# Twelve input loads and six seam stores issued by GpSimd in place of SyncE

## The chip, the core and the metric

The kernel runs on one core of a Trainium2 chip. The metric is the device time of the whole kernel in microseconds, from the first to the last instruction and what lies around them. Before the change it is 2427.23 us, the median of 3 runs (2426.54 to 2429.44).

## What is computed

The input x is 4 images of 32 channels of 128 x 128 pixels. Four layers follow each other; each adds to x a function of the group norm of x (16 groups of 2 channels):

```
x = x + L0(gn(x))   # 15x15 Gabor filters (24 pairs) on every channel, magnitude, transpose,
                    # 1x1 mix of 32*24 channels to 32, instance norm
x = x + L1(gn(x))   # 5x5 convolution with reflected border (written as an FFT product)
x = x + L2(gn(x))   # 3x3 depthwise filters made from the pooled image by a small MLP
x = x + L3(gn(x))   # Hartley transform, 16x16 modes mixed over channels, inverse transform
```

The Gabor layer L0 holds some 2000 of the 2430 us and the change lies within it. Per channel and filter it is `mag = sqrt(re**2 + im**2)` of two 15x15 convolutions, and then `y = w1 @ mag + b1`. The group norm that opens the layer needs the mean and variance of each image.

## The kernel before, in words

**Bodies.** L0 is cut into 256 bodies of two channels each: 4 images, 4 groups of image rows (NQ), 16 bodies a group (CQ). Body t, on TensorE (`body`, matmuls at L1584 to L1628), is an even pass over the plane x, difference and direct passes over the planes d, and a mix into `py`. ScalarE seeds PSUM banks (L830), squares the sums (L835 to L842) and takes roots (L847). VectorE adds the squares (`powers`, L1122), copies the mix weights of the next body (`w1x`, L1139), and splits the magnitude into two halves of 16 bits (L1128, L1130). The copy at L1139 raises the semaphore `w1x_ready`; a memset ahead of body 0 has raised it once already, so that after body t's copy it stands at t + 2.

**Patches.** TensorE reads `patch`, which has two buffers, one for even and one for odd bodies. SyncE's queue fills it: `patches(b, q, cp, buf)` issues four loads of `planes_x` (L484), four of `planes_d` (L489) and a large one of `planes_d` (L492). The first four wait until body n-2 has finished its even passes, the others until it has finished its difference passes (`conv_done`). The planes are DRAM copies of the normalised image and of its column differences. For image 0 they are stored by SyncE's queue too, in pieces (`plane_out`, L449), between the patches of its first bodies: the first block of rows, then the second block, and then the seams, which are those rows of the first block that the second row group reads. `seam(i, SEAM, BLOCK[0][1], half_out[1])` is the larger part of a seam; six of these (two planes_x, four planes_d, 544 KB each) raise `half_out[1]`. SyncE waits for `half_out[1]` before the patches of row group 2, body 32.

**Images 1 to 3.** Their raw input, 12 parts of 512 KB (four an image), is loaded into `X` by SyncE's queue, one part behind the patches of each of the bodies 16 to 27 (`later_input`, L507), and each raises `xt_in` of its image. VectorE needs the parts for the means and variances of these images. In row group 1 (bodies 16 to 31, run 1 of its program) it waits for all four parts of image 1 ahead of `powers(18)`, of image 2 ahead of `powers(22)`, of image 3 ahead of `powers(26)`, and behind each of the four bodies that follow it takes two `bn_stats` (L1174) of the image that has come:

```
for b in range(1, B):
    ve.wait_ge(xt_in[b - 1], 16 * NCH // 2)
    advance_pairs(g, 2 * b - 1, 2 * b + 1, two_sums)
```

**GpSimd.** It stages the second block of image 0 early (`stage(0, 1)`, paced by `w1x_ready` up to body 9), and then waits for `moments`, which VectorE raises when all statistics of images 1 to 3 are there (behind body 29). Then `gather(1, B - 1)` sends the moments through DRAM (L680, L683) with DMAs of GpSimd's own queue, the only ones that it issues in this kernel.

Of the kernel before, what the change touches and what calls it, by code (L numbers as in the profile page):

```python
# [36 lines left out]
B, C, H, W = 4, 32, 128, 128  # L37
P = 128
HR, WR = H // 2, W // 2
NPIX = HR * WR  # L40
# [7 lines left out]
ROW = 2 * PADW  # L48
PROWS = HR + 7
LEAD = 8  # L50
PLANE = 9728
DPL = 16
XPL = 8
# [4 lines left out]
CQ = C // 2  # L58
# [4 lines left out]
YH = HR // 2  # L63
BLOCK = ((0, 21), (21, YH))
ZROWS = 5
AREA = ZROWS + BLOCK[0][1]
AREA1 = YH - BLOCK[0][1] + ZROWS
NWID = W + 2
DWID = WR + 1
CHUNK = 512  # L70
NCH = NPIX // CHUNK
# [20 lines left out]
COPIES = 4  # L92
SEAM = 5
# [11 lines left out]
def build(nc, xt, xn, fw, w1, lw, v1, v2, w3, w3n, const, trig, rows_f, rows_i, out):  # L105
    es = ExitStack()
    with es:
# [312 lines left out]
        block = es.enter_context(nc.Block())  # L420


        @block.sync
        def _(sp):
            for h in range(4):
# [3 lines left out]
            sp.dma_start(fws.rearrange("p a g m -> p (a g m)"), fw).then_inc(fw_in, 16)  # L429
            sp.dma_start(wload[:, 0:CQ * UNITS * C], w1).then_inc(w1_in, 16)  # L430

            def plane_out(b, block, kind, r, yh, c0, c1, signal, a=0, z=None):

                r0, r1 = BLOCK[block][0] + a, BLOCK[block][1] if z is None else BLOCK[block][0] + z
                top = 3 + r if block == 0 and yh == 0 else 0
                bottom = 4 - r if block == 1 and yh == 1 else 0
                buf, row = (HL, kind * AREA + ZROWS + a - top) if block == 0 else (HL1, kind * AREA1)
                rows = top + r1 - r0 + bottom
                early = 4 if top and kind == 1 else 0
                n = early + rows * ROW + (12 if bottom else 0)  # L440
                first = LEAD + (YH * yh + r0 + 3 + r - top) * ROW + (4 if kind == 1 else 0) - early
                if kind == 0:
                    to = bass.AP(planes_x, (b * C + c0) * XPL * PLANE + r * COPIES * PLANE + first,
                                 [[XPL * PLANE, c1 - c0], [PLANE - 1, COPIES], [1, n]])
                else:
                    to = bass.AP(planes_d, (b * C + c0) * DPL * PLANE + ((kind - 1) * 2 + r) * COPIES * PLANE + first,
                                 [[DPL * PLANE, c1 - c0], [PLANE - 1, COPIES], [1, n]])
                src = buf[4 * c0 + 2 * yh + r:4 * c1:4, row * ROW - early:row * ROW - early + n]
                sp.dma_start(to, src.unsqueeze(1).broadcast_to([c1 - c0, COPIES, n])).then_inc(signal, 16)  # L449

            def seam(i, a, z, signal):

                plane_out(0, 0, i // 2, i % 2, 1, 0, C, signal, a, z)

            def half_planes(i, block, yh):

                plane_out(0, block, i // 2, i % 2, yh, 0, C, half_out[2 * yh])

            def chunk_out(n, i):

                plane_out(0, 0, i // 2, i % 2, 0, CHUNKS[n][0], CHUNKS[n][1], first_out[n])

            def all_out(b):
                for block in range(2):
# [3 lines left out]
            def kinds_out(b, body):  # L468

                for (block, kind), at in OUT_AT.items():  # L470
                    for i, u in enumerate(at):
                        if body == first_body(b) + stride(b) * u:
                            if i == 0:
                                sp.wait_ge(staged, staged_by(b, block, kind))
                            plane_out(b, block, kind, i % 2, i // 2, 0, C, planes_out[block][kind])

            def patches(b, q, cp, buf):

# [23 lines left out]
                sp.dma_start(xin[half][:, n * CHUNK:(n + 1) * CHUNK],  # L502
                             xn[:, half * NPIX + n * CHUNK:half * NPIX + (n + 1) * CHUNK]).then_inc(xn_in[half], 16)

            def later_input(n):

                sp.dma_start(X[:, NPIX + n * (2 * CHUNK):NPIX + (n + 1) * (2 * CHUNK)],  # L507
                             xt[:, NPIX + n * (2 * CHUNK):NPIX + (n + 1) * (2 * CHUNK)]).then_inc(xt_in[n // (NCH // 2)], 16)

            sp.wait_ge(zeros_set, 2)  # L510
            for i in range(6):
                if i % 2 == 0:
# [4 lines left out]
            for i in range(6):  # L517
# [2 lines left out]

            READY = {2: first_out[1:2], 4: first_out[2:3], 8: first_out[3:4], 12: first_out[4:5],
                     CQ: (half_out[0], half_out[3])}
            REST = (20, 23, 26, 28, 29, 30)
            for n in range(2, 2 * CQ):
                for signal in READY.get(n, ()):
                    sp.wait_ge(signal, 16 * 6)
                patches(0, n // CQ, n % CQ, n % 2)
                if 2 <= n < 4:
                    for i in range(3 * (n - 2), 3 * (n - 1)):
                        chunk_out(2, i)  # L530
                elif 4 <= n < 7:
                    for i in range(2):
                        chunk_out(3, (n - 4) * 2 + i)
                elif 7 <= n < 9:
                    for i in range(3):
                        chunk_out(4, (n - 7) * 3 + i)
                elif 9 <= n < 15:
                    if n % 2 == 1:
                        sp.wait_ge(staged, staged_by(0, 1, (n - 9) // 2))
                    half_planes(n - 9, 1, 0)  # L540
                    seam(n - 9, 0, SEAM, half_out[3])
                elif 16 <= n < 28:
                    later_input(n - 16)
                if n in REST:
                    seam(REST.index(n), SEAM, BLOCK[0][1], half_out[1])
                if n == CQ + 8:
                    sp.wait_ge(w1_split, 1)
                    sp.dma_start(wload[:, 0:K1 * P], lw).then_inc(lw_in, 16)
# [56 lines left out]
        def _(gp):  # L605
# [25 lines left out]
            def stage(b, block):  # L631

                r0, r1 = BLOCK[block]
                n = r1 - r0
                raw = X[:, b * NPIX + r0 * W:b * NPIX + r1 * W].rearrange("p (r w) -> p r w", w=W)

                def piece(kind, step, i):

                    body = first_body(b) + stride(b) * (PIECES[block, kind][step][1] + i)
                    gp.wait_ge(w1x_ready, body + 1)  # L640
                    return rows(n, PIECES[block, kind][step][0], i)

                def count(kind, step):
                    return PIECES[block, kind][step][0]

                even, odd = pairs[:, 0:n, :, 1], pairs[:, 0:n, :, 0]
                for kind, width in ((0, WR), (1, DWID), (2, WR)):
                    d = even[:, :, 0:WR] if kind == 0 else diff[:, 0:n, 0:width]
                    later = odd if kind == 1 else odd[:, :, 1:DWID]
                    hi, lo = area(kind, 0, block, width), area(kind, 1, block, width)  # L650
                    for i in range(count(kind, 0)):
                        a, z = piece(kind, 0, i)
                        if kind == 0:
                            link(nc.gpsimd.tensor_scalar(norm[:, a:z, 1:1 + W], raw[:, a:z, :], rstd[:, b:b + 1],
                                                         shift[:, b:b + 1], ALU.mult, ALU.add))
                        else:
                            link(nc.gpsimd.tensor_tensor(d[:, a:z, :], later[:, a:z, :], even[:, a:z, 0:width],
                                                         ALU.subtract))
                    if b > 1:
                        gp.wait_ge(planes_out[block][kind], 16 * 4 * (b - 1))  # L660
                    for i in range(count(kind, 1)):
                        a, z = piece(kind, 1, i)
                        link(nc.gpsimd.tensor_copy(hi[:, a:z, :], d[:, a:z, :]))
                    for i in range(count(kind, 2)):
                        a, z = piece(kind, 2, i)
                        last = nc.gpsimd.tensor_tensor(lo[:, a:z, :], d[:, a:z, :], hi[:, a:z, :], ALU.subtract)
                    last.then_inc(staged, 1)
                    gp.wait_ge(staged, staged_by(b, block, kind))

            def gather(j, n):  # L670

                gp.wait_ge(moments, j + 1)
                d = mom_d[j - 1]
                if j == 1:
                    to, src = [[2 * n, P], [1, 2 * n]], [[[16 * n, 16], [0, 8], [1, 16 * n]]]
                elif j == 2:
                    to, src = [[2 * n, 4], [8 * n, C], [1, 2 * n]], [[[0, 4], [8 * n, C], [1, 8 * n]]]
                else:
                    to, src = [[2 * n, 4], [8 * n, C], [1, 2 * n]], [[[0, 4], [16 * n, C // 2], [1, 16 * n]]] * 2
                nc.gpsimd.dma_start(bass.AP(d, 0, to), mom[:, 0:n, :].rearrange("p n s -> p (n s)")).then_inc(mom_out, 16)  # L680
                gp.wait_ge(mom_out, 16 * j)
                for e, ap in enumerate(src):
                    nc.gpsimd.dma_start(gath[e:P:len(src), 0:ap[-1][1]], bass.AP(d, 0, ap)).then_inc(sums_in[j - 1], 16)  # L683

            stage(0, 1)
            gather(1, B - 1)
            gp.wait_ge(wmax_ready, 2)
            nc.gpsimd.partition_all_reduce(wall[:, 1:2], wmax[:, 1:2], P, ABSMAX).then_inc(wall_ready, 1)
# [1409 lines left out]
```

## Time and profile before

| | |
|---|---|
| median of the runs | 2427.23 us |
| the profiled execution | 2432.42 us, its span 2430.2 us |
| TensorE busy, of the span | 2311.3 us (95%) |
| VectorE, ScalarE, GpSimd busy | 1822.4, 1625.2, 333.0 us |
| mean granted TensorE clock | 0.986 |
| DMA | 529.78 MB, mean 218 GB/s |
| SyncE's queue's share of the 16 DMA engines | 73.0% |

TensorE is busy nearly throughout, and the chain that ended last runs through it for 83% of the span. So what matters of another engine is only where TensorE waits for it, and an edit to the DMAs counts where a transfer's end is what the next step of TensorE waits for, directly or through another engine.

### The profile page before, as it was taken

Reading aid. Unit: us, or ns where it says so; the run is one execution under the profiler, and the core shown is the slowest. Engines: PE = TensorE matmul, PEld = TensorE weight load, DVE = VectorE, ACT = ScalarE, POOL = GpSimd, SP = SyncE. Lnnn points to the kernel's source line nnn. Section 1 sums busy time; section 2 is a strip of 40 time slices with the busy share of each in tenths; the row PEclk is TensorE's granted clock in tenths of the full one; section 3 lists DMA queues with packets and bytes.
Section 4 is the critical chain, followed back from the end, with each engine's and each line's share of the span. In section 5 each row is a group of like instructions: output and inputs, shape, how many; then the busy total and the mean of one; then the engine's idle time right before and its main releaser. Section 6 shows DMA issues by size and latency. Waiting matters only on the chain.

```text
span 2430.2 us, 180764 instructions
## 1 busy us (share of the span) xinstructions
PE 2311.3 (95%) x80428; PEld 1517.5 (62%) x80428; DVE 1822.4 (75%) x3287; ACT 1625.2 (67%) x2939; POOL 333.0 (14%) x249
## 2 busy tenths in 40 slices
PE   4899899999999999999999999999999999999876
PEld 2565566666666666666666666666666666575465
DVE  7667788877777777677777776767688886776778
ACT  3676677777777777777777777777777776122170
POOL 1100021110000000000000000000023233432304
PEclk9999999999999999999999999999999999999998
DMA  6799889997788888888888888998777773100123
GB/s 209 240 282 272 264 263 311 299 295 221 231 262 272 262 264 261 241 221 233 261 273 261 264 262 240 252 256 225 221 208 212 202 215 130 62 4 3 48 78 141
DMA packets 163015, 529.78 MB, mean 218 GB/s; under 512 B 40208, under 2 KB 41164, under 8 KB 162000
## 3 DMA queue, kind: packets, MB, share of 16 engines
q1 hardware_dynamic: 162672, 528.05, 73.0%
q8 instruction: 85, 1.39, 0.2%
q14 instruction: 34, 0.28, 0.0%
q0 software_dynamic: 224, 0.06, 0.0%
HBM read 460.14 MB, written 67.80 MB: 217 GB/s over the span
## 4 chain that ended last, share of the span: by engine, by line
PE 83%; DVE 7%; DMA 3%; SPq 3%; issue 2%; ACT 1%; DVEq 0%; ACTq 0%
PE pc L1599 25%; PE pc L1584 21%; PE py L1628 9%; PE pn L1615 7%; PE pw L1615 6%; PE pc L1707 4%; PE pc L1723 3%; PE py L1707 2%; PE pn L1586 2%; PE pw L1586 2%; DMA patch<-planes_d 1%; DMA X<-xt 1%; SPq L489 1%; DVE mhl L1128 1%; DVE mhl L1130 1%
## 5 line engine op out<-in xcount | busy, mean ns | idle before, releaser
L1599 PE MATMUL pc<-patch,fwx 64*32 64x512 f16 x24576 | 841.8, 378 | 20.6 <-ACT pc L830 11.6
L1122 DVE TENSOR_TENSOR sqr<-sqr,sqi 128x512 f32<-128x512 f32 x768 | 486.4, 688 | 414.9 <-ACT sqi L839 396.0
L1584 PE MATMUL pc<-patch,fwx 64*32 64x512 f16 x12288 | 731.0, 380 | 3.9 <-DMA patch<-planes_x 3.8
L1130 DVE TENSOR_TENSOR mhl<-mag,mhl 128x512 f16<-128x512 f32 x768 | 630.9, 822 | 26.3
L1599 PEld LDWEIGHTS pc<-patch,fwx 64*32 64x32 f16 x24576 | 451.3, 92 | 252.5 <-issue 38.4
L1584 PEld LDWEIGHTS pc<-patch,fwx 64*32 64x32 f16 x12288 | 417.1, 92 | 264.8 <-issue 55.2
L847 ACT ACTIVATE mag<-sqr 128x512 f32<-128x512 f32 x768 | 458.3, 631 | 24.0 <-DVE sqr L1122 23.8
L1615 PE MATMUL pn<-patch,fwx 64*32 64x512 f16 x6144 | 434.9, 380 | 0.4 <-issue 0.4
L1615 PE MATMUL pw<-patch,fwx 64*32 64x512 f16 x6144 | 434.4, 380 | 0.0
L1586 PE MATMUL pn<-patch,fwx 64*32 64x512 f16 x6144 | 391.1, 381 | 0.9 <-issue 0.9
L1586 PE MATMUL pw<-patch,fwx 64*32 64x512 f16 x6144 | 387.4, 378 | 0.0
L830 ACT ACTIVATE pc<-pc 128x512 f32<-128x512 f32 x512 | 299.4, 585 | 123.7 <-PE pn L1586 106.8
L1128 DVE CAST mhl<-mag 128x512 f16<-128x512 f32 x768 | 340.7, 444 | 44.6 <-ACT mag L847 44.5
L1628 PE MATMUL py<-mhl,w1x 64*32 64x512 f16 x9264 | 308.9, 376 | 11.0 <-DVE py L1156 6.6
L838 ACT ACTIVATE sqr<-pn 128x512 f32<-128x512 f32 x256 | 152.9, 597 | 233.3 <-PE pn L1615 233.3
L1628 PEld LDWEIGHTS py<-mhl,w1x 64*32 64x32 f16 x9264 | 177.2, 92 | 90.9 <-issue 33.4
L835 ACT ACTIVATE sqr<-pc 128x512 f32<-128x512 f32 x256 | 153.1, 598 | 117.0 <-PE pc L1599 117.0
L1615 PEld LDWEIGHTS pn<-patch,fwx 64*32 64x32 f16 x6144 | 178.6, 92 | 61.4 <-issue 2.4
L1615 PEld LDWEIGHTS pw<-patch,fwx 64*32 64x32 f16 x6144 | 178.3, 92 | 53.8 <-issue 1.6
L1586 PEld LDWEIGHTS pw<-patch,fwx 64*32 64x32 f16 x6144 | 193.1, 92 | 0.9
L1586 PEld LDWEIGHTS pn<-patch,fwx 64*32 64x32 f16 x6144 | 182.3, 92 | 0.5
L842 ACT ACTIVATE sqi<-pc 128x512 f32<-128x512 f32 x256 | 158.3, 618 | 0.0
(235 smaller groups left out, 2230.3 us busy)
## 6 DMA issues: line engine op xcount, KB each, us to landing
patch<-planes_x SPq DMA_DIRECT2D x1024, 136.5 KB, 4.3
patch<-planes_d SPq DMA_DIRECT2D x1024, 136.5 KB, 2.7
patch<-planes_d SPq DMA_DIRECT2D x256, 546.0 KB, 5.6
planes_d<-HL SPq DMA_DIRECT2D x12, 714.0 KB, 7.1
X<-xt SPq DMA_DIRECT2D x16, 512.0 KB, 7.5
out<-X SPq DMA_DIRECT2D x32, 256.0 KB, 2.6
planes_d<-HL SPq DMA_DIRECT2D x16, 374.0 KB, 6.3
planes_x<-HL SPq DMA_DIRECT2D x6, 714.0 KB, 7.3
```

The source lines that it names most:

```text
L830: nc.scalar.activation(odd_bank[ri], re_bank[ri], ACT.Identity).then_inc(seeded, 1)
L835: nc.scalar.activation(sqr[:, 0, :], re_bank[0], ACT.Square)
L842: nc.scalar.activation(sqi[:, 1, :], odd_bank[1], ACT.Square).then_inc(square_done, 1)
L847: nc.scalar.activation(mag[:, ORDER[i], :], sqr[:, ORDER[i], :], ACT.Sqrt).then_inc(mag_done, 1)
L1122: nc.vector.tensor_tensor(sqr[:, p, :], sqr[:, p, :], sqi[:, p, :], ALU.add).then_inc(power_done, 1)
L1128: nc.vector.tensor_copy(mhl[:, par, 0, ORDER[i], :], mag[:, ORDER[i], :]).then_inc(mag_hi, 1)
L1130: ins = nc.vector.tensor_tensor(mhl[:, par, 1, ORDER[i], :], mag[:, ORDER[i], :], mhl[:, par, 0, ORDER[i], :], ALU.subtract)
L1584: nc.tensor.matmul(quadrant(re_bank[ri], half, img), fwx[rows, buf, wt, 4 + 2 * kt + ri, :], moving, start=first, stop=kt == wt == 1)
L1586: last = nc.tensor.matmul(quadrant(c_bank[ri], half, 1 - img), fwx[rows, buf, wt, 8 + 2 * kt + ri, :], moving, start=first, stop=False)
L1599: last = nc.tensor.matmul(quadrant(bank, half, img), fwx[64 * t:64 * t + 64, buf, wt, 2 * kt + ri, :], window(buf, img, t, half, h, 4 * kt ...
L1615: last = nc.tensor.matmul(quadrant(c_bank[ri], half, 1 - img), fwx[64 * t:64 * t + 64, buf, wt, 12 + ri, :], window(buf, img, t, half, h, ...
L1628: last = nc.tensor.matmul(py[32 * phase:32 * phase + 32, half, :], w1x[rows, of, wt, unit, :], mhl[rows, of, h, tile, :], start=False, sto ...
```

## The change

The twelve loads and the six larger seams leave SyncE's queue. GpSimd issues them on its own queue, behind `stage(0, 1)` and ahead of `gather(1, B - 1)`, each behind a wait for `w1x_ready`; `plane_out` takes the queue as an argument and moves to the outer scope. What they transfer and which semaphores they raise stay.

```diff
+        def plane_out(queue, b, block, kind, r, yh, c0, c1, signal, a=0, z=None):
...
+            queue.dma_start(to, src.unsqueeze(1).broadcast_to([c1 - c0, COPIES, n])).then_inc(signal, 16)
...
-            def later_input(n):
-
-                sp.dma_start(X[:, NPIX + n * (2 * CHUNK):NPIX + (n + 1) * (2 * CHUNK)],
-                             xt[:, NPIX + n * (2 * CHUNK):NPIX + (n + 1) * (2 * CHUNK)]).then_inc(xt_in[n // (NCH // 2)], 16)
...
-            REST = (20, 23, 26, 28, 29, 30)
...
-                elif 16 <= n < 28:
-                    later_input(n - 16)
-                if n in REST:
-                    seam(REST.index(n), SEAM, BLOCK[0][1], half_out[1])
...
             stage(0, 1)
+
+            REST = (20, 23, 26, 28, 29, 30)
+            gp.wait_ge(first_staged, 3)
+            for n in range(16, 2 * CQ - 1):
+                gp.wait_ge(w1x_ready, n - 1)
+                if n < 28:
+                    part = slice(NPIX + (n - 16) * 2 * CHUNK, NPIX + (n - 15) * 2 * CHUNK)
+                    nc.gpsimd.dma_start(X[:, part], xt[:, part]).then_inc(xt_in[(n - 16) // (NCH // 2)], 16)
+                if n in REST:
+                    i = REST.index(n)
+                    plane_out(nc.gpsimd, 0, 0, i // 2, i % 2, 1, 0, C, half_out[1], SEAM, BLOCK[0][1])
             gather(1, B - 1)
```

On SyncE's queue, around the patches of body 24 (`conv_done` counts TensorE's passes, `lw` are the weights of the next layer), stood before:

```order
L492 DMA patch<-planes_d 128x1x2184
L507 DMA X<-xt 128x1024
L548 DMA wload<-lw 128x1152 [waits w1_split]
L484 DMA patch<-planes_x 32x1x2184 [waits conv_done]
L484 DMA patch<-planes_x 32x1x2184 x3
L489 DMA patch<-planes_d 32x1x2184 [waits conv_done]
```

and stands now:

```order
L492 DMA patch<-planes_d 128x1x2184
L538 DMA wload<-lw 128x1152 [waits w1_split]
L484 DMA patch<-planes_x 32x1x2184 [waits conv_done]
L484 DMA patch<-planes_x 32x1x2184 x3
L489 DMA patch<-planes_d 32x1x2184 [waits conv_done]
```

The load of `X` behind the patches of a body is gone; the store of a seam, which stood behind it at bodies 20, 23 and 26, and alone at 28, 29 and 30, is gone in the same way.

On GpSimd, from the last staging of image 0 to the first gather, stood before:

```order
L663 CAST HL<-wload 128x11x64 [waits w1x_ready,p_chain]
L666 TENSOR_TENSOR HL<-wload,HL 128x11x64 [waits w1x_ready,p_chain]
L680 DMA mom_d<-mom 128x6 [waits moments,staged]
L683 DMA gath<-mom_d 128x1x48 [waits mom_out]
L688 ISA
```

and stands now:

```order
L653 CAST HL<-wload 128x11x64 [waits w1x_ready,p_chain]
L656 TENSOR_TENSOR HL<-wload,HL 128x11x64 [waits w1x_ready,p_chain]
L683 DMA X<-xt 128x1024 [waits w1x_ready,first_staged,staged]
L683 DMA X<-xt 128x1024 [waits w1x_ready] x4
L440 DMA planes_x<-HL 32x4x2176
L683 DMA X<-xt 128x1024 [waits w1x_ready] x3
L440 DMA planes_x<-HL 32x4x2176
L683 DMA X<-xt 128x1024 [waits w1x_ready] x3
L440 DMA planes_d<-HL 32x4x2176
L683 DMA X<-xt 128x1024 [waits w1x_ready]
L440 DMA planes_d<-HL 32x4x2176 [waits w1x_ready] x3
L670 DMA mom_d<-mom 128x6 [waits moments]
```

Between the staging and the gather there are now 18 DMA issues, paced by `w1x_ready`: the load of n waits until that semaphore stands at n - 1.

## Rows read from the trace of the kernel before

**Rows 1.** Windows: busy us of each engine, clock, DMA share, GB/s

```profile
165.00:195.00 30.00, 30.00 (x1109) 19.06 (x1096) 22.61 (x43) 24.16 (x45) 0.00 (x0) 1.00 1.02 282
195.00:210.00 15.00, 11.03 (x312) 5.68 (x302) 6.31 (x12) 5.86 (x12) 0.00 (x0) 0.77 0.97 266
240.00:270.00 30.00, 28.04 (x1010) 18.37 (x992) 20.64 (x39) 19.42 (x37) 0.00 (x0) 1.00 1.03 296
270.00:285.00 15.00, 9.67 (x256) 5.08 (x264) 8.57 (x17) 7.01 (x14) 0.00 (x0) 0.77 0.59 181
...
560.00:630.00 70.00, 69.97 (x2544) 45.25 (x2536) 56.08 (x98) 54.11 (x102) 7.82 (x5) 1.00 0.77 222
```

**Rows 2.** Waits between 165 and 300 us: total, times, longest

```profile
DVE sqr L1122 <- DMA X<-xt: 18.8, 3, 9.0
...
PE pc L1599 <- ACT pc L830: 10.0, 3, 5.7
```

**Rows 3.** Timeline of VectorE: start, us, operation, idle before and its releaser

```profile
182.93 0.22 DVE L1139 COPY w1x<-w1hl 128x256 f16<-128x256 f16 x1
...
191.02 0.22 DVE L1139 COPY w1x<-w1hl 128x256 f16<-128x256 f16 x1
...
201.69 1.90 DVE L1122 TENSOR_TENSOR sqr<-sqr,sqi 128x512 f32<-128x512 f32 x3 [7.25 <-DMA X<-xt]
...
220.11 0.22 DVE L1139 COPY w1x<-w1hl 128x256 f16 x1
...
235.19 1.90 DVE L1122 TENSOR_TENSOR sqr<-sqr,sqi 128x512 f32<-128x512 f32 x3 [2.57 <-DMA X<-xt]
...
250.91 0.22 DVE L1139 COPY w1x<-w1hl 128x256 f16 x1
...
259.75 0.22 DVE L1139 COPY w1x<-w1hl 128x256 f16 x1
...
273.35 1.90 DVE L1122 TENSOR_TENSOR sqr<-sqr,sqi 128x512 f32<-128x512 f32 x3 [8.99 <-DMA X<-xt]
...
299.68 0.22 DVE L1139 COPY w1x<-w1hl 128x256 f16 x1
```

**Rows 4.** Chain that ended last, 170 to 300 us: start, us, piece

```profile
191.69 9.76 DMA X<-xt
...
228.85 6.11 DMA X<-xt
...
260.59 12.53 DMA X<-xt
```

**Rows 5.** Line L1139 between 1201 and 1500 us: count, ns, first and last start

```profile
L1139 DVE COPY w1x<-w1hl x39: 217/220/224, 1205.8 to 1493.9; 128x256 f16 x35, 128x256 f16<-128x256 f16 x4
```

**Rows 6.** Timeline of ScalarE, the squares of two bodies

```profile
195.66 0.59 ACT L839 ACTIVATE sqi<-pw 128x512 f32<-128x512 f32 x1
...
265.58 0.59 ACT L839 ACTIVATE sqi<-pw 128x512 f32<-128x512 f32 x1
```

**Rows 7.** Timeline of GpSimd, its first DMA issue

```profile
306.22 0.86 POOL L680 DMA_DIRECT2D mom_d<-mom  x1 [185.08 <-DVE mom L995]
```

**Rows 8.** Waits of SyncE's queue between 165 and 300 us

```profile
SPq L489 <- PE pc L1599: 31.8, 13, 9.9
```

**Rows 9.** DMA issues, whole span: count, KB each, us from issue to landing

```profile
X<-xt SPq DMA_DIRECT2D x16, 512.0 KB, 7.5
...
planes_d<-HL SPq DMA_DIRECT2D x4, 544.0 KB, 8.6
...
wload<-lw SPq DMA_DIRECT2D x1, 576.0 KB, 9.8
...
gath<-mom_d POOLq DMA_DIRECT2D x1, 24.0 KB, 6.4
```

**Rows 10.** DMA issues between 240 and 270 us, the large patch load

```profile
patch<-planes_d SPq DMA_DIRECT2D x4, 546.0 KB, 9.8
```

**Rows 11.** DMA issues between 560 and 630 us, the large patch load

```profile
patch<-planes_d SPq DMA_DIRECT2D x10, 546.0 KB, 5.4
```

More of the change, by code:

```diff
@@ L420, in build @@
         block = es.enter_context(nc.Block())
+        def plane_out(queue, b, block, kind, r, yh, c0, c1, signal, a=0, z=None):
+            r0, r1 = BLOCK[block][0] + a, BLOCK[block][1] if z is None else BLOCK[block][0] + z
+            top = 3 + r if block == 0 and yh == 0 else 0
+            bottom = 4 - r if block == 1 and yh == 1 else 0
+            buf, row = (HL, kind * AREA + ZROWS + a - top) if block == 0 else (HL1, kind * AREA1)
+            rows = top + r1 - r0 + bottom
+            early = 4 if top and kind == 1 else 0
+            n = early + rows * ROW + (12 if bottom else 0)
+            first = LEAD + (YH * yh + r0 + 3 + r - top) * ROW + (4 if kind == 1 else 0) - early
+            if kind == 0:
+                to = bass.AP(planes_x, (b * C + c0) * XPL * PLANE + r * COPIES * PLANE + first,
+                             [[XPL * PLANE, c1 - c0], [PLANE - 1, COPIES], [1, n]])
+            else:
+                to = bass.AP(planes_d, (b * C + c0) * DPL * PLANE + ((kind - 1) * 2 + r) * COPIES * PLANE + first,
+                             [[DPL * PLANE, c1 - c0], [PLANE - 1, COPIES], [1, n]])
+            src = buf[4 * c0 + 2 * yh + r:4 * c1:4, row * ROW - early:row * ROW - early + n]
+            queue.dma_start(to, src.unsqueeze(1).broadcast_to([c1 - c0, COPIES, n])).then_inc(signal, 16)
         @block.sync
@@ L430, in _ @@
             sp.dma_start(wload[:, 0:CQ * UNITS * C], w1).then_inc(w1_in, 16)
[L432 to L449, printed above, removed]
             def seam(i, a, z, signal):
-                plane_out(0, 0, i // 2, i % 2, 1, 0, C, signal, a, z)
+                plane_out(sp, 0, 0, i // 2, i % 2, 1, 0, C, signal, a, z)
             def half_planes(i, block, yh):
-                plane_out(0, block, i // 2, i % 2, yh, 0, C, half_out[2 * yh])
+                plane_out(sp, 0, block, i // 2, i % 2, yh, 0, C, half_out[2 * yh])
             def chunk_out(n, i):
-                plane_out(0, 0, i // 2, i % 2, 0, CHUNKS[n][0], CHUNKS[n][1], first_out[n])
+                plane_out(sp, 0, 0, i // 2, i % 2, 0, CHUNKS[n][0], CHUNKS[n][1], first_out[n])
             def all_out(b):
@@ L474, in kinds_out @@
                                 sp.wait_ge(staged, staged_by(b, block, kind))
-                            plane_out(b, block, kind, i % 2, i // 2, 0, C, planes_out[block][kind])
+                            plane_out(sp, b, block, kind, i % 2, i // 2, 0, C, planes_out[block][kind])
             def patches(b, q, cp, buf):
```

## The prediction

> **What bounds the kernel now.** I read first the table of stages by windows. The row for 560 to 630 us stands for the steady part of layer L0: 69.97 of 70 us of TensorE busy, the DMA engines at 0.77 with 222 GB/s. Before it two stretches stick out: 195 to 210 us with 312 matmuls and 270 to 285 us with 256, where 30 us at full pace (165 to 195) hold 1109. In both the granted clock falls to 0.77, that is, part of the stretch runs at 1.2 in place of 2.4 GHz, behind a gap in TensorE's work [rows 1]. The list of waits for 165 to 300 us gives the cause: VectorE waited three times, 18.8 us in all, for a load of `X` from `xt`, and TensorE waited 10.0 us for ScalarE's seed of a bank [rows 2]. The two are one chain: `powers` of bodies 18, 22 and 26 wait for the four input parts of images 1, 2 and 3; the roots wait for `powers`, the next seed stands behind the first root on ScalarE, and TensorE's difference pass waits for the seed. The timeline of VectorE shows the waits at 201.69, 235.19 and 273.35 us (7.25, 2.57 and 8.99 us idle) [rows 3], and the chain that ended last runs at just these places through the last load of each image: issued at 191.69, 228.85 and 260.59 us, landed 9.76, 6.11 and 12.53 us later [rows 4].
>
> What the stretch loses in all: 39 copies at L1139, one a body, start from 1205.8 to 1493.9 us, so a body takes 288.1 / 38 = 7.58 us in steady state [rows 5]. From body 17's copy (191.02) to body 29's (299.68) are 12 bodies in 108.66 us, where 12 x 7.58 = 90.96 would do: 17.7 us lost, the slow clock included. Of these the five bodies from 220.11 to 259.75, with the mild second wait, lose 39.64 - 37.9 = 1.7 us. The rest, 16.0 us, lies about the first and the third wait [rows 3].
>
> **When the loads would start.** SyncE issues load n behind the patches of body n, which wait for the difference passes of body n-2. GpSimd issues it once `w1x_ready` stands at n-1, which is the copy of body n-3. For the last part of image 1 (n = 19) that is body 16's copy, at 182.93 us in place of 191.69; for image 2 (n = 23) body 20's, 220.11 in place of 228.85; for image 3 (n = 27) body 24's, 250.91 in place of 260.59 [rows 3, 4]. So each load starts 8.7 to 9.7 us earlier, somewhat over a body. GpSimd is free for it: its first DMA at 306.22 us has 185.08 us of idle time before it, and took 0.86 us to issue [rows 7]. I take that for each of the 18.
>
> Are they early enough? VectorE can begin `powers` of body 18 when the square at L839 is there, 195.66 + 0.59 = 196.25 us, and of body 26 at 265.58 + 0.59 = 266.17 us [rows 6]; of body 22 at 235.19 - 2.57 = 232.62 us, when its own work was done. With the landings of before the loads end at 182.93 + 0.86 + 9.76 = 193.6, 220.11 + 0.86 + 6.11 = 227.1 and 250.91 + 0.86 + 12.53 = 264.3 us. Margins: 2.7, 5.5 and 1.9 us. All three waits go, and with the gaps the fall of the clock: 16.0 us at most, or up to 17.7 if the mild one also goes in full.
>
> **What is late next: the 16 DMA engines.** The bytes stay, and the pauses of TensorE in which the queues emptied (share 0.59 and 181 GB/s at 270 to 285 us) go. Undisturbed, patches take 222 GB/s [rows 1]. A load of 512 KB (0.524 MB) each body adds 0.524 / 7.58 us = 69, together 291 GB/s. Over the eight bodies 20 to 27 three seams of 544 KB and the weights `lw` of 576 KB come on top [rows 9], 2.26 MB in 60.6 us or 37 GB/s: 328 in all. With such a mix and the engines full the trace shows 296 GB/s (240 to 270 us) and 282 (165 to 195) [rows 1]. The shortfall is 32 x 60.6 us = 1.94 MB, 6.6 us of transfer, or by the lower rate 2.8 MB, 9.9 us. Part of that is covered, as patches are fetched ahead: the large patch load went from 5.4 to 9.8 us of landing time while TensorE lost those 1.7 us, so 4.4 us of lateness are carried free [rows 10, 11]. What is left is 2.2 to 5.5 us lost to late patches, against 1.7 before: 0.5 to 3.8 us more. I take the middle, 2.2, since both rows hold a part of that mix.
>
> The other edits cost nothing. SyncE's queue sheds 18 issues, but in this stretch it waits 31.8 us for TensorE at L489 [rows 8], so it was not late. The six seams start about a body earlier, and body 32's patches, which wait for them, come later than both. `gather` stands behind the new loop on GpSimd; the loop's last wait is body 27's copy and `moments` come behind body 29, so no one waits for it. No instruction is added on TensorE, VectorE or ScalarE.
>
> **A rule that speaks against it.** The row shows a GpSimd issue of 0.86 us [rows 7], and a load of only 24 KB on GpSimd's queue that landed after 6.4 us [rows 9]; VectorE worked on beside both. The Trainium skill (SBUF — State Buffer, the section on two separate sides) warns that a DMA issued from GpSimd has its descriptors written by GpSimd, which is locked out while VectorE runs certain fast copies; it gives 3.1 us in place of 0.62 for such a DMA. By that figure each load would land some 2.5 us later, and the third would miss its margin by 0.6 us; this is an estimate from that page. Its effect as worked out from rows is rival C.
>
> **Sum.** -16.0 + 2.2 = -13.8 us. The profiled execution took 2432.42 us, so the changed kernel would take 2418.6 under the profiler's conditions; that execution lies 5.2 us above the median of the runs, 2427.23, from which I take the difference: 2413.4 us. In the steady bodies behind it TensorE has no gap in which the gain could be lost [rows 1], and all that follows is paced by bodies.
>
> **The rivals.**
>
> A, the forecast: the waits go, the DMA engines take 0.5 to 3.8 us back. With the mild wait gone too (17.7), and with twice the upper cost (7.6): 2409.5 to 2418.8. Chance 0.58.
>
> B, the engines take most of it back: the loads land in time, but from body 20 on patches set the pace. For it speaks the share of 1.02 to 1.03 in both full windows; against it that TensorE kept its pace at 165 to 195 us with the load of one part a body [rows 1]. The lower rate without the cover costs 9.9 us: -16.0 + 9.9 = -6.1, 2421. Chance 0.15.
>
> C, loads from GpSimd land late. The nearest row is the gather, 24 KB in 6.4 us; the large patch load of 546 KB needs 5.4 on SyncE's queue [rows 9, 11], so a small transfer is already 1 us slower, and by bytes nearly all of its 6.4 could be a fixed delay; I add 4 us. Then the first and third loads miss by 1.3 and 2.1 us. TensorE waits that long, 3.4, and may drop its clock once more, 1.8 each: -13.8 + 7.0 = -6.8, 2420. Chance 0.08.
>
> D, slower: SyncE's and GpSimd's queues share the engines. Before, a load stood in line with the patches; now it is served beside the patches that are due next. If the transfer time of each of the 18 falls on patches that TensorE waits for, which needs the 4.4 us of cover to be used up from the first bodies on, the price is 12 x 0.524 MB + 6 x 0.557 MB over 296 GB/s = 32.5 us, less the cover, 28, against 16.0 gained: +12, 2439. It ends above the old time from the point where half of these 32.5 us, 16, fall on patches that TensorE waits for. Against it: at 165 to 195 us they cost TensorE nothing. Chance 0.09.
>
> E, the change doesn't do what it says: the waits on GpSimd and its issues bring the loads no earlier than SyncE did, and the three waits stay as long. Against it: GpSimd's 185 us of idle time. Time 2427, within 3 us. Chance 0.10.
>
> **How the numbers follow.** 0.2% of 2427, about what a measurement of this kernel can tell from no change, is 4.9 us: faster means under 2422.4. A, B and C lie under it, 0.58 + 0.15 + 0.08 = 0.81, of which 0.01 is set over for B's upper end: 0.80. Same is E and that 0.01: 0.11. Slower is D: 0.09. The range reaches from 2408 (the whole 17.7 us and a little of the spread of the runs) up over B and C to E, 2427, and leaves out D and some of E.
>
> **What the profile of the changed kernel would show.** The wait of VectorE for `X` gone from the list, or under 2 us in all. Copies of bodies 17 and 29 some 93 to 96 us apart. No window with a clock of 0.77 between 165 and 300 us. The loads on GpSimd's queue, issued about a body before those of SyncE, landing within 12 us. DMA share at 1.0 from 165 to 270 us with 300 GB/s or more, and waits of TensorE for `patch` somewhat longer than before. The forecast is wrong if TensorE's gaps return with `patch` as their releaser (B, D), or if VectorE's wait stays (C, E).

## The result, and the profile after

The changed kernel takes 2422.57 us (median of 22 runs, 2418.5 to 2433.07) against 2430.61 us of the kernel before, measured beside it (22 runs, 2421.31 to 2435.24). The ratio is 0.998, with a 95% interval from 0.9971 to 0.999: faster by 0.2%, 4.9 us by the ratio, with 2.4 to 7.0 us as the interval. The two medians lie 8.0 us apart, the two means 5.9; this text goes by the ratio. The forecast was 13.8 us faster. The direction was right, the size was not: by the ratio the gain is about a third of it.

The profiled execution of after took 2420.83 us with a span of 2418.7 us (2432.42 and 2430.2 before). These two profiles alone would say 11.6 us, more than twice what the runs say by the ratio; this gap is the first thing that the experiments had to explain.

Windows of the changed kernel, with the columns of [rows 1] (busy us of TensorE, its weight loads, VectorE, ScalarE and GpSimd, the clock, the DMA share, GB/s):

```profile
165.00:195.00 30.00, 28.32 (x1032) 17.07 (x1024) 19.57 (x38) 22.33 (x43) 1.59 (x3) 1.00 1.02 276
195.00:210.00 15.00, 15.00 (x561) 9.28 (x545) 11.55 (x23) 11.45 (x23) 1.76 (x3) 1.00 1.03 313
...
240.00:270.00 30.00, 27.47 (x992) 16.57 (x984) 23.14 (x46) 20.65 (x40) 2.86 (x5) 1.00 1.02 320
270.00:285.00 15.00, 15.00 (x562) 10.11 (x547) 12.59 (x25) 11.44 (x23) 0.54 (x1) 1.00 0.93 300
```

The two windows that had a clock of 0.77 in [rows 1] now run at 1.00 and hold 561 and 562 matmuls in place of 312 and 256. But the window from 165 to 195 us, which held 1109 before, holds 1032, and the DMA share stays at 1.02 to 1.03 until 270 us.

The waits of the changed kernel between 140 and 310 us (who waited for whom, total, times, longest):

```profile
POOL X L683 <- DVE w1x L1140: 119.0, 12, 40.2
DVE sqr L1123 <- ACT sqi L840: 33.9, 19, 3.6
...
PE pc L1600 <- DMA patch<-planes_d: 3.5, 5, 1.8
...
PE pc L1600 <- ACT pc L831: 2.5, 3, 1.2
```

VectorE's wait for `X`, 18.8 us in [rows 2], is gone, and TensorE's wait for the seed fell from 10.0 to 2.5 us. TensorE's own wait for `patch` grew: 3.5 us here, and 8.3 and 6.1 us in two further executions of the changed kernel, against 0.9 to 2.3 us in four executions of the kernel before.

GpSimd's issues in the changed kernel (start, us, idle before and its releaser), first and last load and the first seam, and then line L683 in full with its landings:

```profile
162.44 0.86 POOL L683 DMA_DIRECT2D X<-xt  x1 [40.25 <-DVE w1x L1140]
...
195.77 0.70 POOL L440 DMA_DIRECT2D planes_x<-HL  x1
...
249.34 0.53 POOL L683 DMA_DIRECT2D X<-xt  x1 [6.40 <-DVE w1x L1140]
```

```profile
L683 POOL DMA_DIRECT2D X<-xt x12: 527/530/864, 162.4 to 249.3; - x12
...
DMA to landing us min/median/max: 6.8/9.2/9.5
```

The issues take 0.53 to 0.86 us and the loads land after 6.8 to 9.5 us; none is late. Copies of bodies 13, 17 and 29 on VectorE, the marks that the rest of this text uses:

```profile
161.56 0.22 DVE L1140 COPY w1x<-w1hl 128x256 f16 x1
...
194.74 0.22 DVE L1140 COPY w1x<-w1hl 128x256 f16<-128x256 f16 x1
...
289.71 0.22 DVE L1140 COPY w1x<-w1hl 128x256 f16 x1
```

From body 17 to body 29 are 95.0 us, against 108.7 in [rows 3] and 91.0 in steady state: 13.7 us less, what the forecast said. From body 13 to 17, where the forecast expected no change, are 33.2 us, against 30.3 in steady state.

### The profile page after: what moved, and what is told of

Its sections match the earlier page's. It is cut to its first block, busy times and chain, and to the rows that moved or that the text cites. A ratio compares the mean times of both kernels' runs of the same rounds, so it can differ in the third digit from the quotient of the medians.

```text
span 2418.7 us, 180764 instructions
## 1 busy us (share of the span) xinstructions
PE 2304.6 (95%) x80428; PEld 1520.4 (63%) x80428; DVE 1821.6 (75%) x3287; ACT 1625.0 (67%) x2939; POOL 342.7 (14%) x267
## 4 chain that ended last, share of the span: by engine, by line
PE 85%; DVE 7%; DMA 2%; issue 2%; SPq 2%; ACT 1%; DVEq 0%; ACTq 0%
PE pc L1600 25%; PE pc L1585 21%; PE py L1629 10%; PE pn L1616 7%; PE pw L1616 6%; PE pc L1708 4%; PE pc L1724 3%; DMA patch<-planes_d 2%; PE py L1708 2%; PE pn L1587 2%; PE pw L1587 2%; SPq L489 1%; DVE mhl L1129 1%; DVE mhl L1131 1%; SPq L484 1%
## 5 line engine op out<-in xcount | busy, mean ns | idle before, releaser
L1629 PEld LDWEIGHTS py<-mhl,w1x 64*32 64x32 f16 x9264 | 176.7, 92 | 91.3 <-issue 32.9
```

Of the source, the lines that this page charges most:

```text
L1629: last = nc.tensor.matmul(py[32 * phase:32 * phase + 32, half, :], w1x[rows, of, wt, unit, :], mhl[rows, of, h, tile, :], start=False, sto ...
```

## The experiments

There were twelve runs: the kernel before three more times and the changed one twice more, each part alone, the same loads at another time or on the other queue, and three that move the loads out of the stretch. For each profile the distances between the copies of bodies 13, 17 and 29 are set out here, from VectorE's timeline; steady state is 30.3 and 91.0 us.

| kernel | 13 to 17 | 17 to 29 | 13 to 29 | VectorE's waits for X |
|---|---|---|---|---|
| before, first profile | 30.8 | 108.7 | 139.4 | 18.8 |
| before, again | 30.5 | 100.6 | 131.1 | 14.9 |
| before, third | 30.5 | 100.1 | 130.6 | 15.3 |
| before, fourth | 30.8 | 101.3 | 132.1 | 15.2 |
| after, first profile | 33.2 | 95.0 | 128.2 | none |
| after, again | 35.1 | 97.1 | 132.2 | none |
| after, third | 32.8 | 97.0 | 129.8 | none |
| loads only on GpSimd | 34.2 | 95.0 | 129.1 | none |
| seams only on GpSimd | 31.2 | 102.4 | 133.6 | 14.9 |
| loads a body earlier, SyncE | 31.4 | 98.4 | 129.9 | none |
| GpSimd, a body later | 31.4 | 98.6 | 130.0 | 13.6 |
| all loads at the start | 31.0 | 90.6 | 121.6 | none |
| spread | 32.2 | 91.3 | 123.6 | none |
| spread, later start | 30.8 | 90.6 | 121.4 | none |

### Is the stall always that long? The kernel before, three times more

No edit. What was expected:

> The kernel before, unchanged, once more. In the profile before, the twelve bodies between the copies of bodies 17 and 29 took 108.7 us (91.0 in steady state) and VectorE waited 18.8 us for X. Theory 'varies': how late the loads land differs between executions, and the profile before was a bad one; then this one shows the wait for X well under 18.8 us (5 to 14) and the twelve bodies in 97 to 105 us. Rival 'fixed': the wait is 18.8 us within 2 and the twelve bodies 108.7 within 2, and what differs between executions lies elsewhere.

> The kernel before a third time, to size its loss between the copies of bodies 13 and 29 (139.5 and 131.1 us in the two profiles so far, 121.3 in steady state). Theory 'varies': between 127 and 140 us, not near 139.5; the lower it is, the shorter the waits for X. Rival 'fixed at two levels': within 1 us of one of the two.

> The kernel before a fourth time, as the third: theory 'varies' expects bodies 13 to 29 in 127 to 140 us and the mean of the four below 136, rival 'fixed at two levels' within 1 us of 139.5 or 131.1.

Measured: the waits for `X` are 14.9, 15.3 and 15.2 us, over the 5 to 14 that 'varies' wanted for the first of them; what varies far more is what a wait costs. Bodies 17 to 29 take 100.6, 100.1 and 101.3 us. The first theory, that the profile before was a bad one, holds. On how it varies the two further runs do not decide: 130.6 and 132.1 us from body 13 to 29, and a mean of 133.3 over the four, are what 'varies' said, and both also lie within about 1 us of 131.1, as the rival of two levels wants. The first profile, on which the forecast rested, stands alone some 8 us above the others. Four profiles can't say how often it comes. VectorE's three waits in the third profile of the kernel before (start of the work, us, idle before it):

```profile
199.44 1.90 DVE L1122 TENSOR_TENSOR sqr<-sqr,sqi 128x512 f32<-128x512 f32 x3 [4.88 <-DMA X<-xt]
...
230.53 1.90 DVE L1122 TENSOR_TENSOR sqr<-sqr,sqi 128x512 f32<-128x512 f32 x3 [2.87 <-DMA X<-xt]
...
266.28 1.90 DVE L1122 TENSOR_TENSOR sqr<-sqr,sqi 128x512 f32<-128x512 f32 x3 [7.53 <-DMA X<-xt]
```

The first is 4.88 us where [rows 3] have 7.25. The load that it waits for was issued at the same time, but landed 2.4 us sooner; this is its piece in the chain that ended last, to be held against 191.69 and 9.76 in [rows 4]:

```profile
191.81 7.38 DMA X<-xt
```

Why it landed sooner stays open. The gap in TensorE's work is shorter by the same 2.4 us. Here is its first difference pass behind the wait (start, us, idle before it) in the third profile of before:

```profile
201.43 1.50 PE L1599 MATMUL pc<-patch,fwx 64*32 64x512 f16 x48 [1.59 <-ACT pc L830]
```

and in the first one:

```profile
203.67 2.76 PE L1599 MATMUL pc<-patch,fwx 64*32 64x512 f16 x48 [3.97 <-ACT pc L830]
```

Behind the gap of 1.59 us the 48 matmuls take 1.50 us. Behind the gap of 3.97 us they take 2.76, and from 204 to 208 us the granted clock is 0.50, that is 1.2 GHz. From 195 to 210 us the clock is 0.77 in the first profile [rows 1], and 1.00 in each of the three others; this is the third:

```profile
195.00:210.00 15.00, 13.41 (x496) 8.82 (x485) 10.16 (x20) 10.52 (x20) 0.00 (x0) 1.00 1.02 298
```

So the first wait costs the twelve bodies some 6.4 us in the first profile (17 to 20: 29.1 us, 22.7 in steady state), and 1.3 us in the third (24.0). Behind the third wait the clock fell to 0.50 in all four profiles.

### Does the change cost something before body 17? The changed kernel, twice more

No edit. What was expected:

> The changed kernel, unchanged, once more. In its first profile the twelve bodies from 17 to 29 took 95.0 us and the four from 13 to 17 33.2 (30.3 in steady state, 30.8 before). Theory 'early price': the loads cost TensorE late patches in bodies 13 to 17, two us or more in each execution: 32.5 to 34. Rival 'chance': the 33.2 was this execution's, and it is 30.3 to 31.5 here.

> The changed kernel a third time. Bodies 13 to 29 took 128.2 and 132.2 us so far. Theory 'early price': bodies 13 to 17 in 32.5 us or more once again and 17 to 29 in 94 to 98, so that 13 to 29 lie at 127 to 132. Rival 'chance': 13 to 17 in under 31.5.

Measured: 35.1 and 32.8 us from body 13 to 17, after 33.2. The price is there in each execution: 'early price' holds, though 35.1 is over its range, and 'chance' falls. What TensorE waited for, in the chain that ended last of the second execution, between 160 and 200 us (start, us, piece):

```profile
169.61 11.16 DMA patch<-planes_d
181.00 1.50 PE pc L1600 x40
...
187.68 9.27 DMA patch<-planes_d
197.17 1.50 PE pc L1600 x41
```

The large patch load, 5.4 us undisturbed [rows 11], takes 11.16 us here, already between the first and the third input load.

### One part alone: loads, or seams

Loads only (core of the edit against the changed kernel; the seams go back to SyncE's queue):

```diff
-            gp.wait_ge(first_staged, 3)
-            for n in range(16, 2 * CQ - 1):
+            for n in range(16, 28):
...
-                if n in REST:
-                    i = REST.index(n)
-                    plane_out(nc.gpsimd, 0, 0, i // 2, i % 2, 1, 0, C, half_out[1], SEAM, BLOCK[0][1])
```

> Only the twelve loads go to GpSimd, the six seams stay on SyncE. Theory 'loads': all of the gain comes from the earlier loads, so the ratio is that of the whole change, 0.998 within 0.001, and VectorE's wait for X is under 2 us. Rival 'seams': the seams on SyncE's queue hold back the patches, and half of the gain or more goes: 0.999 to 1.000.

Measured: ratio 0.9985 (0.9972 to 0.9998), no wait for `X`, 129.1 us from body 13 to 29. That is the whole change within its interval, which reaches into the range of 'seams' too.

Seams only (against the changed kernel; the loads go back to SyncE's queue):

```diff
-                if n < 28:
-                    part = slice(NPIX + (n - 16) * 2 * CHUNK, NPIX + (n - 15) * 2 * CHUNK)
-                    nc.gpsimd.dma_start(X[:, part], xt[:, part]).then_inc(xt_in[(n - 16) // (NCH // 2)], 16)
```

> Only the six seams go to GpSimd, the twelve loads stay on SyncE. Theory 'loads': the waits for X stay, at 14 us or more in all, and the ratio is 1.000 within 0.001. Rival 'seams': without the seams in SyncE's line the loads behind them land earlier, the waits shrink by a third or more and the ratio is 0.999 or less.

Measured: ratio 0.999 (0.9977 to 1.0004), the waits stay:

```profile
DVE sqr L1127 <- DMA X<-xt: 14.9, 3, 6.1
PE pc L1604 <- ACT pc L835: 7.4, 4, 3.9
```

The ratio of 0.999 fits both theories; the traces decide. The waits for `X` did not shrink below the 14.9 to 15.3 us of the kernel before (its first profile apart). They go with the loads and with them alone, so theory 'loads' holds for the waits. How the gain in time divides between loads and seams stays within the noise.

### The queue, or the time of the bytes?

The loads a body earlier, on SyncE's own queue (against the kernel before):

```diff
-                elif 16 <= n < 28:
-                    later_input(n - 16)
+                if 15 <= n < 27:
+                    later_input(n - 15)
```

> The kernel before with each load one body earlier on SyncE's own queue (behind the patches of bodies 15 to 26), seams as before. Theory 'ring': the loads cost TensorE late patches in bodies 13 to 17 because GpSimd's queue is served beside SyncE's; in SyncE's line they do not: 30.3 to 31.3 us for these four bodies, the waits for X under 4 us, the twelve bodies 17 to 29 in 93 to 97 us, and a ratio below the change's: 0.996 to 0.998. Rival 'bytes': the cost comes from the bytes a body earlier, whoever issues them: 33 us or more for bodies 13 to 17 (or 12 to 17), ratio 0.998 or above.

Measured: ratio 1.0007 (0.9992 to 1.0022), no gain. Its loads were issued from 163.7 to 248.6 us, as on GpSimd (162.4 to 249.3), and bodies 13 to 17 took 31.4 us, near what 'ring' said. 'Ring' missed the ratio and the 93 to 97 us for bodies 17 to 29; 'bytes' met the ratio and missed its 33 us. The loss has only moved: bodies 17 to 29 took 98.4 us, without a wait for `X`. The chain of this kernel between 225 and 262 us:

```profile
229.98 11.11 DMA patch<-planes_d
241.32 1.50 PE pc L1599 x39
...
248.00 12.10 DMA patch<-planes_d
260.33 1.51 PE pc L1599 x40
```

Late patches again, 11.11 and 12.10 us. On SyncE's queue the loads landed after 6.2 to 16.0 us, on GpSimd's, in the changed kernel, after 6.8 to 9.5. Line L507 of this kernel:

```profile
L507 SPq DMA_DIRECT2D X<-xt x12: 585/589/599, 163.7 to 248.6; - x12
...
DMA to landing us min/median/max: 6.2/8.3/16.0
```

The Trainium skill (DMA: Bandwidth & Descriptors, the section on SWDGE, HWDGE and iDMA) says that queues of different engines share the same 16 DMA engines, so that issuing from several saves only the time to issue. For the bytes this case agrees: whichever queue the loads stand in, the share is about 1.0 and TensorE waits for `patch`. The pair that differs by the queue of the loads alone, but for a few us in when they are issued, is this kernel and the one with only the loads on GpSimd (seams on SyncE in both). Their intervals, 0.9992 to 1.0022 and 0.9972 to 0.9998, overlap, so a gain from the queue itself is not shown. Their traces, one each, differ in which transfer is late: the loads landed after 6.2 to 16.0 us on SyncE's queue and 8.4 to 10.0 on GpSimd's, and bodies 13 to 17 took 31.4 and 34.2 us.

The changed kernel with its issues one body later:

```diff
-                gp.wait_ge(w1x_ready, n - 1)
+                gp.wait_ge(w1x_ready, n)
```

> The changed kernel with each GpSimd issue one body later (w1x_ready at n, about when SyncE issued the loads). Theory 'ring': late patches return one body later, so bodies 13 to 17 take 32 us or more even so, and VectorE's waits for X come back in part (2 to 8 us in all); the ratio is 0.999 to 1.001. Rival 'bytes': with the loads at the time of the kernel before, bodies 13 to 17 take 30.3 to 31.3 us, and the waits for X are those of before, 12 us or more.

Measured: ratio 0.9988 (0.9972 to 1.0005), 31.4 us from 13 to 17, with three loads issued between these copies in place of four. That is nearer to 'bytes' than to the 32 us of 'ring': GpSimd's queue by itself is not seen to delay the patches there. The waits for `X` are back, 13.6 us, as 'bytes' said:

```profile
202.42 1.90 DVE L1123 TENSOR_TENSOR sqr<-sqr,sqi 128x512 f32<-128x512 f32 x3 [5.64 <-DMA X<-xt]
...
268.30 1.90 DVE L1123 TENSOR_TENSOR sqr<-sqr,sqi 128x512 f32<-128x512 f32 x3 [4.94 <-DMA X<-xt]
```

The third wait is 4.94 us where the kernel before had 7.5 to 9.0. All four ways to put the twelve loads within these bodies (two queues, two times) end at 128 to 134 us from body 13 to 29, the first profile of before apart. The trade is the same each time: a wait for `X`, or a wait for `patch`.

### Room on the DMA engines: the loads elsewhere

All twelve loads issued by GpSimd as soon as image 0 is in:

```diff
+            gp.wait_ge(xt0_in[3], 16)
+            for n in range(3 * (NCH // 2)):
+                part = slice(NPIX + n * 2 * CHUNK, NPIX + (n + 1) * 2 * CHUNK)
+                nc.gpsimd.dma_start(X[:, part], xt[:, part]).then_inc(xt_in[n // (NCH // 2)], 16)
             gp.wait_ge(fmax_ready, 1)
```

> The changed kernel with all twelve loads issued by GpSimd at the start, as soon as image 0 is in; the seams where the change has them. What the loads cost in bodies 13 to 29 is then read from their absence. Theory 'bytes and room': without them TensorE loses next to nothing there: bodies 13 to 17 in 30.3 to 30.8 us and 17 to 29 in 91 to 92.5, no wait for patches over 1 us in all; what is lost moves to the first bodies, up to 20 us. Rival 'something else in the stretch': 17 to 29 stay at 94 us or more.

Measured: 31.0 and 90.6 us, 121.6 in all, which is steady state but for 0.3 us. With the loads elsewhere and the seams still in the stretch, its loss is gone: it was the loads'. The start pays for it: the first copy comes at 51.5 us in place of 43 to 44, and the one time is 2424.97 us. A window of this kernel, to be held against 240 to 270 us above:

```profile
240.00:270.00 30.00, 30.00 (x1109) 20.31 (x1099) 25.18 (x49) 23.16 (x44) 1.63 (x3) 1.00 0.90 275
```

The share is 0.90 and TensorE has no gap.

Then the same loads spread over the free room, as a version that should beat both. Four parts early, the other eight and the six seams one at a time, on the copies of bodies 12 to 27:

```diff
+            later_input(0)
...
                     gp.wait_ge(w1x_ready, body + 1)
+                    if b == 0 and body in (1, 3, 5):
+                        later_input((body + 1) // 2)
...
+            AT = {12: (4, None), 14: (5, None), 15: (None, 0), 16: (6, None), 18: (7, None), 19: (None, 1), 20: (8, None),
+                  21: (9, None), 22: (None, 2), 23: (10, None), 24: (11, None), 25: (None, 3), 26: (None, 4), 27: (None, 5)}
+            for t, (n, i) in AT.items():
+                gp.wait_ge(w1x_ready, t + 2)
```

> A version meant to beat both: GpSimd issues image 1's four loads early (one before its staging, three beside bodies 1, 3 and 5), and the other eight loads and the six seams one a body, from body 12's copy to body 27's, with gaps. Theory 'room': bodies 13 to 17 take 30.3 to 31.3 us and 17 to 29 91 to 93.5 us, no waits for X; bodies 0 to 9 lose up to 3 us more than the 85 to 86 of the other kernels; ratio 0.994 to 0.997. Rival 'ring': any load on GpSimd's queue costs late patches by itself, early ones too: bodies 0 to 9 lose 5 us or more, and the ratio is 0.998 or above.

Measured: ratio 0.9953 (0.9935 to 0.997), 2416.85 us; bodies 17 to 29 in 91.3 us, 13 to 17 in 32.2, a little over what 'room' said. The first copy comes at 46.7 us, but body 9's at 129.2, where the kernel before has 128.4 to 129.8: the early load costs nothing by then.

With the first four beside bodies 1, 3, 5 and 7 and none ahead of them:

```diff
-            later_input(0)
...
-                    if b == 0 and body in (1, 3, 5):
-                        later_input((body + 1) // 2)
+                    if b == 0 and body in (1, 3, 5, 7):
+                        later_input(body // 2)
```

> The spread version without a load ahead of the first bodies: image 1's four loads beside bodies 1, 3, 5 and 7. Theory 'room': the first copy comes at 43 to 44 us again (46.7 in the spread version) and bodies 0 to 9 take 83 to 86 us, so the ratio is at or below that version's 0.9953, to 0.993. Rival 'paid anyway': the load at bodies 5 and 7 meets SyncE's stores, bodies 0 to 9 take 87 us or more, ratio 0.9955 or above.

Measured: ratio 0.9968 (0.9954 to 0.9983), 2417.25 us. The first copy is at 43.2 us and bodies 0 to 9 take 86.2 us, 0.2 us over what 'room' said. The ratio did not improve, which is the part of 'paid anyway' that came true. The intervals of the two versions overlap, and which one is better stays open. Two of its windows:

```profile
195.00:210.00 15.00, 15.00 (x563) 9.60 (x547) 12.72 (x24) 11.45 (x23) 1.09 (x2) 1.00 0.94 255
...
240.00:270.00 30.00, 30.00 (x1108) 20.32 (x1096) 25.18 (x49) 23.01 (x44) 2.19 (x4) 1.00 0.95 292
```

Bodies 13 to 29 take 121.4 us: all of the loss is gone, for the same bytes on the same two queues. Both versions are faster than the kernel before, and by their ratios, 0.9953 and 0.9968 against 0.998, faster than the changed kernel too, though that is taken over sets of runs of their own, and the second's interval overlaps that of the change.

## Why the prediction missed

**What bounds, and the chain.** Right. The waits for `X` are gone in all three profiles of after and with the loads alone, and stay with the seams alone. That the fall of the clock goes with them held in two of the three: in the third execution the clock is 0.50 from 252 to 254 us, behind a wait for `patch` of 2.02 us.

**What the stretch loses (16.0 us about the first and third wait).** This step failed, and it is the larger part of the miss. The arithmetic on [rows 3, 5] was right for that execution, but it was taken as the kernel's. Three further profiles lose 9.2 to 10.4 us from body 17 to 29 in place of 17.7. By the same arithmetic the term itself, first and third wait together, is 9.1, 8.1 and 8.7 us in them, not 16.0: the first wait costs 0.4 to 1.3 us in place of 6.4, the third 6.8 to 8.4 in place of 9.6. The term was sized from one profile whose first load landed 2.4 us late enough to open a gap of 3.97 us, with the fall of the clock behind it.

**When the loads would start, and whether they are early enough.** Right: 162.44 to 249.34 us, a little over a body earlier; 0.53 us to issue where 0.86 was taken; all three waits gone.

**What is late next (0.5 to 3.8 us more).** Right in kind, and wrong in where it begins. For bodies 17 to 29 the forecast was 1.7 + 2.2 = 3.9 us of loss; the three profiles of after lose 4.0, 6.1 and 6.1. But the sum of bytes was made for bodies 20 to 27 alone. The first load goes out on body 13's copy, and bodies 13 to 17 lose 2.5 to 4.8 us, 3.4 on average, against 0.1 to 0.5 before. This term is not in the sum at all. The row from 165 to 195 us, in which TensorE lost nothing with a share of 1.02 [rows 1], was read as room; the same stretch of after, with the loads a body earlier, says that there was little left. The cover of 4.4 us failed too. It was read from the median of four loads, 9.8 us; in the first profile of after the medians are 7.2, 8.0 and 8.6 us (from 165, 195 and 240 us on), less than that, and TensorE waited all the same, for single loads of 9.55 and 10.93 us in the chain.

**The sum.** On the marks, the four profiles of before take 133.3 us on average from body 13 to 29, the three of after 130.0. That is 3.3 us, where the ratio gives 4.9 (2.4 to 7.0); against the first profile of before alone it would be 9.4. Bodies 17 to 29 gain 6.3 us and bodies 13 to 17 give 3.1 back. So the mechanism pays half of what it takes away in the same stretch, and what it takes away had been sized from an execution that lost nearly twice as much as the other three.

**The rivals.** The result lies near B's number (the engines take most of it back, 6.1 us faster), which had 0.15. In part that is luck: the engines did take much of it back, but B, too, starts from the 16.0 us, and has the patches late from body 20 on, not from 13. C did not happen: no load from GpSimd was late. As to the lock that the Trainium skill describes (SBUF — State Buffer, the section on two separate sides), an issue took 0.53 us while VectorE was busy for 23.14 of 30 us (240 to 270 us of the changed kernel), so no run here shows it. D's price, patches late beside the loads of a second queue, was seen in bodies 13 to 17, with 3.4 of the 28 us that it was given. E is excluded by the issue times.

**The range** held the changed kernel's median, 2422.57, because it reached up over B and C to E; the forecast itself was 2413.4. What it missed is the size of the difference from the kernel before, 4.9 against 13.8 us.

## What to carry to other kernels

Size a stall from several executions before you sell its removal, above all one that ends with a fall of TensorE's clock: here a transfer that landed 2.4 us later made a stall of 1.3 us into one of 6.4. Where the 16 DMA engines stand at a share of 1.0, an earlier start for one transfer is paid by another, and the sum of bytes has to begin at the first body in which the moved transfer runs. The remedy is to move bytes to where the engines have room: the same loads, spread from the first bodies on, took all of the loss away, when neither an earlier issue nor another queue did.

## What the runs showed of the hardware that was not expected

The length of a gap in TensorE's work did not by itself decide whether the granted clock fell. In the kernel before, the 48 matmuls behind gaps of 0.7 to 1.6 us took 1.5 us, and behind gaps of 4.0 to 5.7 us 2.76 us each time, in four executions. In between, other kernels show both. Here are the first matmuls behind such gaps with the seams alone on GpSimd, then in the third execution of the changed kernel, then with GpSimd a body later:

```profile
233.74 2.76 PE L1604 MATMUL pc<-patch,fwx 64*32 64x512 f16 x48 [2.56 <-ACT pc L835]
...
250.73 1.77 PE L1600 MATMUL pc<-patch,fwx 64*32 64x512 f16 x48 [2.02 <-DMA patch<-planes_d]
...
270.28 1.50 PE L1600 MATMUL pc<-patch,fwx 64*32 64x512 f16 x48 [2.68 <-ACT pc L831]
```

Behind the first two the clock falls to 0.50 (234 to 237 and 252 to 254 us); behind the third, the longest, it stays at 1.00. What decides it stays open.

Loads of 512 KB on GpSimd's queue landed after 6.8 to 10.6 us in three executions of the changed kernel, while the engines were full. On SyncE's queue they landed after 5.8 to 12.5 us in four executions of the kernel before, and after 6.2 to 16.0 issued a body earlier: the latest landings were on SyncE's queue. The queue alone does not account for it: with the seams taken off SyncE's queue the loads there landed after 6.3 to 9.6 us. What orders the two queues was not measured by itself.

The time from body 35's copy to the end of the span differs between executions by 7 us, from 2079.0 to 2086.4 us, over kernels whose work there is the same. The four executions of before lie at 2082.7 to 2085.6 us, the three of after at 2081.2 to 2082.7; whether the change has a part in this, and where it arises, stays open. It is why a gain of 3 us on the marks needs many runs to be seen in the times.
